# Differences for tie ranking made by ScalarE in the mask's buffer, and two exponentials issued earlier

**Profiler page.** One profiled execution on the slowest core, in us unless ns is written; L12 is line 12 of the kernel. 1 busy time (PEld: TensorE's weight loads), 2 busy tenths in 40 slices (PEclk: granted clock), 3 DMA queues, 4 the chain that ended last, 5 costly groups with the idle time before them and its releaser, 6 DMA issues.

```text
span 1534.3 us, 13659 instructions
## 1 busy us (share of the span) xinstructions
PE 1158.2 (75%) x4532; PEld 812.7 (53%) x4532; DVE 1222.1 (80%) x1946; ACT 560.6 (37%) x1244; POOL 241.3 (16%) x149
## 2 busy tenths in 40 slices
PE   3788898499683989991598669840980559999998
PEld 2455677377562745440355334520650447888887
DVE  2699877887796079998899989998999891777774
ACT  3454444245121256950466555640110133211110
POOL 0000010110110010221011002100110440544430
PEclk9988999799896999996699879975995789999999
DMA  5022210111100010220001000100020000122211
GB/s 165 1 96 103 76 64 30 58 59 50 59 11 4 11 58 1 89 82 34 1 35 69 35 1 35 69 35 0 28 83 0 26 1 0 59 93 92 86 71 38
DMA packets 22598, 73.22 MB, mean 48 GB/s; under 512 B 2896, under 2 KB 11024, under 8 KB 16368
## 3 DMA queue, kind: packets, MB, share of 16 engines
q1 hardware_dynamic: 16192, 60.86, 11.3%
q10 hardware_dynamic: 4608, 6.29, 1.1%
q0 software_dynamic: 1712, 5.12, 1.0%
HBM read 63.87 MB, written 8.39 MB: 47 GB/s over the span
## 4 chain that ended last, share of the span: by engine, by line
DVE 55%; PE 33%; issue 5%; ACT 4%; DVEq 1%; POOL 1%; DMA 1%; ACTq 0%; POOLq 0%
PE pM L1359 28%; DVE junk L862 16%; DVE low L904 5%; DVE top L906 5%; DVE low L960 3%; DVE nmax L840 3%; PE pL L1359 3%; PE pM L1469 2%; DVE low L944 2%; DVE em L969 1%; DVE em L933 1%; ACT ew L502 1%; DVE low L958 1%; DVE stats L801 1%; DVE junk L962 1%
## 5 line engine op out<-in xcount | busy, mean ns | idle before, releaser
L1469 PE MATMUL pM<-ident,em 128*128 128x128 f32 x448 | 67.4, 300 | 251.6 <-DVE dinv L1153 250.6
L1359 PE MATMUL pM<-g,adjb 128*128 128x512 f32 x512 | 222.9, 592 | 0.5 <-ACT g L592 0.5
L560 ACT ACTIVATE emt<-pM 128x512 f32<-128x512 f32 x128 | 70.6, 596 | 390.8 <-PE pM L1469 390.8
L862 DVE SCALAR_TENSOR_TENSOR junk<-ew,cur 128x2048 uint8<-128x2048 f32 x88 | 203.3, 2365 | 3.7 <-issue 2.9
L1469 PEld LDWEIGHTS pM<-ident,em 128*128 128x128 f32 x448 | 58.5, 155 | 267.7 <-DVE dinv L1153 258.4
L1359 PEld LDWEIGHTS pM<-g,adjb 128*128 128x128 f32 x512 | 97.2, 190 | 117.6 <-issue 115.8
L1359 PE MATMUL pM<-r,emt 128*128 128x256 f32 x512 | 129.8, 410 | 8.2 <-ACT emt L560 8.2
L1359 PE MATMUL pM<-xc,adjb 128*128 128x257 f32 x512 | 123.3, 396 | 7.4 <-ACT ew L502 5.1
L1359 PE MATMUL pM<-xc,emt 128*128 128x256 f32 x512 | 124.6, 398 | 3.4 <-ACT emt L560 2.4
L1359 PEld LDWEIGHTS pM<-r,emt 128*128 128x128 f32 x512 | 104.0, 207 | 31.6 <-issue 9.8
L1359 PEld LDWEIGHTS pM<-xc,adjb 128*128 128x128 f32 x512 | 100.9, 200 | 27.6 <-issue 6.3
(11 more groups left out here) (299 smaller groups left out, 2009.6 us busy)
## 6 DMA issues: line engine op xcount, KB each, us to landing
adjb<-in_adjt SPq DMA_DIRECT2D x48, 1024.0 KB, 4.9
pu_spill<-pub ACTq DMA_DIRECT2D x16, 256.0 KB, 2.2
pub<-pu_spill SPq DMA_DIRECT2D x16, 256.0 KB, 5.1
r<-in_x SPq DMA_DIRECT2D x1, 2048.0 KB, 8.4
z_spill<-aux POOLq DMA_DIRECT2D x16, 128.0 KB, 2.1
xc<-z_spill POOLq DMA_DIRECT2D x1, 2048.0 KB, 9.5
g<-in_x SPq DMA_DIRECT2D x1, 2048.0 KB, 11.2
out_x<-ew ACTq DMA_DIRECT2D x16, 128.0 KB, 1.7
```

The lines of the kernel that those rows point to most:

```text
L560: act.activation(emt[:, 4 * c:4 * c + 4, :], pT[1 - c % 2][:, :], ACT.Copy).then_inc(s_et, 1)
L862: passes.append(mark(dve.scalar_tensor_tensor(like_ew(junk[:, t % 2, :], t), ew_of(t), cur[:, col(t), 0:1], ew_of(t), ALU.is_ge, ALU.mult, ...
L1359: return pe.matmul(out, lhs, rhs, start=(k == 0), stop=(k == n - 1))
L1469: ins = pe.transpose(pT[1 - c % 2][:, m * P:(m + 1) * P], columns(em_of(T), T, i), ident[:, :])
```

**Old kernel.**

| | before |
|---|---|
| median of 3 runs | 1531.19 us (1530.53 to 1543.28) |
| profiled execution, its own time | 1536.44 us |
| its span | 1534.3 us |
| PE busy | 1158.2 us, 75% |
| DVE (VectorE) busy | 1222.1 us, 80% |
| ACT (ScalarE) busy | 560.6 us, 37% |
| POOL (GpSimd) busy | 241.3 us, 16% |
| chain that ended last | DVE 55%, PE 33%, issue 5%, ACT 4% |

**Task.**

```python
def _adj_from_feats(Xa, W1, W2, W3):
    Q = Xa @ W1
    K = Xa @ W3
    logits = Q @ W2 @ K.T / TAU
    idx = jnp.argsort(-logits, axis=1)
    vals = jnp.take_along_axis(logits, idx, axis=1)
    csum = jnp.cumsum(jax.nn.softmax(vals, axis=1), axis=1)
    k_i = jnp.sum(csum < P_NUC, axis=1) + 1          # P_NUC = 0.9
    ...
    keep = jnp.take_along_axis(keep_sorted, inv, axis=1)
    masked = jnp.where(keep, logits, -jnp.inf)
    return jax.nn.softmax(masked, axis=1)

for s in range(STEPS):                                # STEPS = 2
    A = _adj_from_feats(Xa, W1, W2, W3)
    Xf = Rf @ Xf
    Xb = Rb @ Xb
    Xa = A @ Xa
    Z = Z + (Xf @ U1[s] + Xb @ U2[s] + Xa @ U3[s])
```

**Change tried.** In step 1, ScalarE makes `side` for the second pair of the first three groups (tiles 18, 19, 22, 23, 26, 27), as an activation with scale and bias, and writes it into the tile's own mask buffer `em` instead of `low`. It is queued behind the copies of the group's second tile and waits for the thresholds of the group and for the transposes of tile T - 2. VectorE waits for it where it made `side` itself. In step 0, the exponentials of tiles 10 and 14 and the logits that follow them (tiles 11 and 15) are queued ahead of the transposes and copies of tiles 2 and 6 instead of behind them. `tside` is the bias, made with the thresholds.

```diff
@@ -144,6 +144,7 @@
         fjunk = u3[:, :, :].rearrange("p a n -> p (a n)").bitcast(mybir.dt.uint8)[:, 0:2 * N].rearrange("p (a n) -> p a n", a=2)
         unit = sb("unit", [P, 2 * G4])
         quota = sb("quota", [P, 2 * G4])
+        tside = sb("tside", [P, 2 * G4])
         low0 = sb("low0", [P, G4])
         cur = sb("cur", [P, 2 * G4, 2])
         lo = sb("lo", [P, 2 * G4, 2])
@@ -252,6 +253,8 @@
         s_md = sem("h_products_read_by_vector")
         s_wl = sem("score_weights_ready")
         s_slb = sem("s_left_spread")
+        s_tf = sem("thresholds_settled")
+        s_side = sem("sides_ready")
         s_slc = sem("s_left_copied")
         s_sco = sem("scores_ready")
         s_lr = sem("leaky_ready")
@@ -299,6 +302,19 @@
         def em_of(T):
 
             return ew_of(T - G4) if T % NT >= NT - 2 else em[:, T % 2, :]
+
+        def ahead_of_kept(u):
+
+            return u > 0 and u % G4 == 2 and u + 2 * G4 < NT
+
+        def side_ahead(T):
+
+            return NT <= T < 2 * NT - G4 and T % G4 >= G4 // 2
+
+        def side_of(T):
+
+            buf = em_of(T) if side_ahead(T) else low[:, N // 2:N]
+            return buf.bitcast(I16)[:, 0:N]
 
         def col(T):
 
@@ -525,6 +541,13 @@
                     act.activation(fjunk[:, n % 2, :], ew_of(T), ACT.Relu, bias=thr[:, k:k + 1], scale=1.0,
                                    accum_out=fev[:, col(T), k:k + 1]).then_inc(s_fe, 1)
 
+            def side(T):
+
+                q = (T - NT) // G4
+                act.wait_ge(s_tf, q + 1)
+                act.wait_ge(s_emu, NCH * (T - 1))
+                act.activation(side_of(T), ew_of(T), ACT.Identity, bias=tside[:, col(T):col(T) + 1], scale=SIDE).then_inc(s_side, 1)
+
             def p_copy(t):
                 act.wait_ge(s_S, t + 1)
                 if t > 0:
@@ -646,13 +669,15 @@
                     pu_copy(j)
                     if j < G4:
                         exps(G4 + j + 1)
+                if ahead_of_kept(u):
+                    exps(u + 2 * G4)
                 if u >= 0:
                     kept_columns(u, 0, 2)
                 if j < NT:
                     p_columns(j + 1)
                 if u >= 0:
                     kept_columns(u, 2, 4)
-                    if u + 2 * G4 < NT:
+                    if u + 2 * G4 < NT and not ahead_of_kept(u):
                         exps(u + 2 * G4)
                 if j < NT:
                     pu_copy(j + 1)
@@ -696,6 +721,9 @@
             s_scaled(5)
             for u in range(NT):
                 kept_columns(NT + u, 0, 4)
+                if u % G4 == 1 and side_ahead(NT + u + 1):
+                    side(NT + u + 1)
+                    side(NT + u + 2)
                 if u + 2 * G4 < NT:
                     exps(NT + u + 2 * G4)
                     evals(NT + u + 2 * G4, 0, EVALS // 2)
@@ -954,8 +982,11 @@
 
                 c, b = col(T), T % G4
                 rank = low[:, 0:N // 2].bitcast(F16)
-                side = low[:, N // 2:N].bitcast(I16)
-                link(dve.tensor_scalar(side, ew_of(T), tf[:, c:c + 1], SIDE, ALU.subtract, ALU.mult))
+                side = side_of(T)
+                if side_ahead(T):
+                    dve.wait_ge(s_side, (T - NT) // G4 * 2 + T % G4 - 1)
+                else:
+                    link(dve.tensor_scalar(side, ew_of(T), tf[:, c:c + 1], SIDE, ALU.subtract, ALU.mult))
                 link(dve.tensor_scalar(ranked(), side, 0.0, 1.0 / N, ALU.is_equal, ALU.mult))
                 link(dve.tensor_tensor_scan(rank, ranked(), ranked(), 0.0, ALU.add, ALU.max))
                 dve.scalar_tensor_tensor(mass[:, c:c + 1], rank[:, N - 1:N], unit[:, c:c + 1], above[:, b:b + 1], ALU.mult, ALU.add)
@@ -1101,7 +1132,9 @@
                     settle(hi, T, G4, main)
                     C = parts(T, G4)[0]
                     dve.tensor_scalar(unit[:, C], tf[:, C], float(N), None, ALU.mult)
-                    link(dve.tensor_scalar(quota[:, C], ties[:, C], 1.0 / N, None, ALU.mult))
+                    dve.tensor_scalar(quota[:, C], ties[:, C], 1.0 / N, None, ALU.mult)
+                    link(dve.tensor_scalar(tside[:, C], tf[:, C], 4.0, -SIDE, ALU.min, ALU.mult))
+                    dve.nop().then_inc(s_tf, 1)
 
             def keep_pair(s, k):
 
@@ -1548,6 +1581,8 @@
                         logits(G4 + j + 1)
                     s_first(j + 1, NT // 2, NT)
                     p_u(j)
+                if ahead_of_kept(u):
+                    logits(u + 2 * G4 + 1)
                 if u >= 0:
                     transpose_kept(u, 0, 2)
                 if j < NT:
@@ -1558,7 +1593,7 @@
                 if j < NT:
                     p_u(j + 1)
                 if u >= 0:
-                    if u + 2 * G4 + 1 < NT:
+                    if u + 2 * G4 + 1 < NT and not ahead_of_kept(u):
                         logits(u + 2 * G4 + 1)
                     ax(u, NT // 2, NT)
                     transpose_kept(u + 1, 0, 2)
```

**Estimate beforehand.** The prediction took VectorE, searching and masking in sequence, to bound both steps where the change acts. From 1531 us it added 35 of step 1 stalls and subtracted 12 gained in step 0: 1554 us, range 1539 to 1565.

**Effect.** Slower: a run takes 2.4% more time than it did.

| | before | after |
|---|---|---|
| median | 1533.79 us (4 runs) | 1572.32 us (4 runs, 1567.26 to 1574.08) |
| ratio after / before | | 1.0235, 95% interval 1.0216 to 1.0255: slower |
| span of the profiled execution | 1534.3 us | 1571.1 us |
| DVE (VectorE) busy | 1222.1 us | 1211.0 us |
| ACT (ScalarE) busy | 560.6 us | 573.0 us |

What follows compares the result with a forecast made beforehand.

Steps and rivals of the forecast that it cites:

- The direction: Whole kernel: slower by over 1% given 0.76, within 1% 0.18, faster by over 1% 0.06.
- The chain: Step 1: ScalarE's pass queues behind the preceding tile's copies, held by TensorE's 14 us adjacency product; tile 22 13.6 us late.
- The length of a pass: Step 1, ScalarE's new passes: one pass over 2048 elements takes 2.00 us.
- The stalls of step 1: Tiles 18 to 27: the three changed pairs lose 11, 12 and 12 us, and all 35 us reach the kernel time.
- The gain of step 0: Moved exponentials start behind a copy ending at 228.0 instead of 234.36; logits come 6 us sooner, twice: 12 us gained.

**Why the prediction was right in direction and too small.**

**The steps that failed.** The direction and the stalls themselves were forecast rightly; two terms of the sum were not. The stalls were let through at their net length, 35 us, with nothing for what follows a stall, and step 1 lost 43.3 us. Step 0 was to gain the whole shift of the moved exponential twice, 12 us, and gained 6.5 us in the two profiles.

**The cause of the loss.** ScalarE's passes came too late, and VectorE, which sets the pace in step 1, stood idle for three waits of 15.3 us, 45.8 us in all. With the same passes in the same places but read by nobody, and VectorE making its differences itself, the kernel took 1536.5 us in place of 1572.3; with only the first pass of each pair queued one tile earlier, 1539.6 us. The chain was read rightly: the passes stood in ScalarE's queue behind the copies of the whole preceding tile, and those waited for transposes that TensorE does after a 13.89 us adjacency product. The Trainium skill says that the instruction queues of ScalarE and VectorE are strictly first in, first out ("Perfetto Trace Analysis", section "Tensor Engine Instruction (MATMUL, LD_WEIGHTS)"); this trace agrees, with the two passes starting at 940.68, right behind a copy that began at 939.71, although the transposes that freed the first tile's buffer had been copied by 909.5, 31 us before.

**The length of a pass.** It was taken as 2.00 us from a like pass; two measured 3.89 us together. The Trainium skill ("ScalarE: Activation LUTs", section "What ACT_TABLE_LOAD costs") puts such a pass over 2048 elements at about 1990 ns; the trace agrees.

**The stalls of step 1: right.** The prediction let VectorE go on about 14 us late in the first tile of each pair and gave 1.6 us back in the second, 35 us for three pairs. Measured against the profile before, the lag grew by 13.9, 13.9 and 13.8 us at the first tiles and shrank by 2.4 us at each second, 34.4 us together.

**What follows the stalls: left out.** From release to release the three pairs cost 12.0, 13.9 and 15.0 us, 41 us and not 35, and 2.4 us more come between and behind them. Of this, 2.5 us stand at one row maximum (tile 31). VectorE released tiles 22 and 23 late, TensorE had nothing to do for 10.7 us until then, its granted clock was 0.50 in the 2 us behind that (it was 1.00 at the same work in the profile before), and VectorE then waited 2.58 us for the next logits, where it had not waited before:

```profile
979.85 1.97 PE L1502 MATMUL pM<-ident,em 128*128 128x128 f32 x8 [10.72 <-DVE dinv L1186]
...
993.15 2.29 DVE L868 TENSOR_REDUCE nmax<-pL 128x1 f32<-128x2048 f32 x1 [2.58 <-PE pL L1392]
```

Another 2.2 and 2.5 us stand where VectorE reads the flags of a pair before it goes on, in the second and the third pair; why that takes longer after a stall was not found.

**The gain of step 0: half of what was forecast.** Two times 6 us were forecast, 12 in all. In the two profiles it is 6.5 us, and with the step 0 part alone the kernel was 7.5 us faster (ratio 0.9951). The first exponential did move from 234.36 to 228.68, but TensorE then waited 3.21 us for it, and the logits behind it ran at a granted clock of 0.50 (1.2 GHz), one matmul each 0.43 us, in place of 1.00 (2.4 GHz) and 0.22 us: 1.7 us of the 6 went there. The Trainium skill ("TensorE: Matmul & The Clock Gate", section "Wait — 56ns, not 53.3ns?") gives 426.7 and 215.7 ns for a matmul of this width at the two clocks, as the trace has them. In the second move TensorE ran at its full clock, and the gain was again 4.0 us: TensorE was itself only 2 us ahead of its old time when it came to this work, not 4, probably because it had waited at the first move. Some 1.5 of the 8 us then went before the next release. In all five traces of kernels with these two moves the first moved logits came after a wait of 3.2 us and began at the lower clock, and the second came after the same wait at the full clock; from the release ahead of the first move to the one behind the second these kernels gained 6.8 to 8.5 us on the profile before.

**The sum.** Forecast 1531 + 35 - 12 = 1554 us, measured 1572.3. The 18 us are some 8 us of follow-up costs in step 1 (43.3 in place of 35), 5.5 us of step 0's gain that did not come, and 2.6 us because the kernel before itself was at 1533.8 in these runs; about 2 us are not assigned. Of the 8 us, 2.5 are traced to TensorE's idle time, 4.7 only to the place where they arise. The range ended at 1565, too low, since it had nothing in it for what a stall does to the engines around it.

**What the offload could have brought.** With both passes early, the second in a buffer of its own, and no wait left, the kernel took 1526.2 us, against 1526.9 with no passes on ScalarE at all: nothing that the times can tell. In the two traces step 1, from its first masks to its last, is 3.2 us shorter with the passes on ScalarE. VectorE saves 8.8 us of passes but meets TensorE's logits earlier and waits 4.7 us more for them (12.2 in place of 7.5 us), and the scan of each second tile and the operation behind it take 0.7 us longer, 2.1 us in all; a masking pass that took 2.35 in place of 2.70 us in each first tile gives 1 us back. And with the passes in the changed places but unread it took 1536.5, 9.6 us more than without them, because each of the first two pairs of passes holds back an exponential by 3.7 us, and with it TensorE's logits. Behind the stalls of the changed kernel little of this cost can be seen, as VectorE is late there by itself: before the row maximum of tile 27 it waited 2.07 us for the logits, against 5.12 us with the passes unread and 1.12 us in the kernel before.

**What to carry to other kernels.**

Work moved to an idle engine is ready when that engine's queue gets to it, not when its inputs are: before moving it, follow what stands ahead of it in that queue, and what that waits for (here the copies of another tile, and an adjacency product of 14 us that those had to wait for). An engine that is busy 37% of the time can still be in the way: 4 us of passes ahead of each of two exponentials cost 9.6 us at the other end. When a stall on the pacing engine is forecast, leave room above the stall itself: here 34 us of net stalls became 43, 2.5 us of it since TensorE, fed by that engine, went idle and came back at its lower clock.

**What the runs showed of the hardware.**

- TensorE's granted clock was 0.50 in the 3.5 us after it had waited 3.21 us for the first moved exponential; after the same wait before the second moved logits it was 1.00. In the 23 us ahead of the first wait TensorE was busy for 22.0, in the 25 us ahead of the second for 24.4. So the same edit lost 1.7 us to the clock in one place and nothing in the other, and what made the difference is open.
- A scan on VectorE over 2048 elements took 4.83 us in place of 4.42 in the second tile of each changed pair when the differences lay in the separate 4 KB buffer. What it met there was not looked into.
